# A fused two-layer kernel with its steps in other orders on four engines, and other places for filler matmuls

**Profiler page.** How to read it: one execution, slowest core, us unless ns; L and a number is a source line. 1 busy time by engine, 2 the same in 40 slices (tenths; PEclk the granted TensorE clock), 3 DMA queues, 4 the chain that set the end, 5 groups by cost and what they waited for, 6 DMA issues and landing times.

```text
span 314.2 us, 6661 instructions; the slowest of 8 cores (312.0 to 314.2 us)
## 1 busy us (share of the span) xinstructions
PE 296.5 (94%) x2474; PEld 236.9 (75%) x2474; DVE 205.4 (65%) x625; ACT 175.3 (56%) x384; POOL 99.8 (32%) x245
## 2 busy tenths in 40 slices
PE   6989998999999999999999998999989889999995
PEld 4889996999755554464699986999888756656695
DVE  2776478344798965673387458444999946637785
ACT  3535523334746477579964533325434698897731
POOL 4020127501300114326601032630246488364000
PEclk9799997999999999999999999999999999999999
DMA  7993000000000000000000000000000000000001
GB/s 137 332 316 147 3 0 3 0 2 1 2 0 0 0 2 2 1 0 2 2 3 0 2 0 2 0 3 1 2 0 3 1 2 0 2 2 1 2 19 51
DMA packets 2048, 8.24 MB, mean 26 GB/s; under 512 B 224, under 2 KB 992, under 8 KB 1760
## 3 DMA queue, kind: packets, MB, share of 16 engines
q1 hardware_dynamic: 2016, 7.81, 8.3%
HBM read 7.28 MB, written 0.52 MB: 25 GB/s over the span
## 4 chain that ended last, share of the span: by engine, by line
PE 66%; DVE 19%; ACT 7%; issue 3%; POOL 3%; DVEq 0%; ACTq 0%; POOLq 0%
PE psum L566 7%; PE psum L569 6%; PE psum L567 6%; PE psum L669 6%; PE psum L680 6%; DVE big_r L1598 5%; PE psum L786 4%; PE psum L915 3%; PE psum L554 3%; PE psum L750 3%; PE psum L923 3%; PE psum L770 3%; PE psum L898 3%; PE psum L546 2%; PE psum L839 2%
## 5 line engine op out<-in xcount | busy, mean ns | idle before, releaser
L1598 DVE TENSOR_REDUCE big_r<-psum 128x4 fp32r<-128x1024 f32 x32 | 37.6, 1221 | 11.7 <-PE psum L757 11.6
L566 PE MATMUL psum<-big_r,rW_halves 128*128 128x256 f32 x128 | 37.1, 290 | 0.8 <-DVE rW_halves L1438 0.8
L1231 POOL TENSOR_TENSOR rstd<-var_eps,minus_half 128x2 f32<-128x2 f32 (+1 forms) x24 | 18.0, 753 | 56.4 <-DVE var_eps L1381 56.3
L569 PE MATMUL psum<-big_r,rW_halves 128*128 128x256 f32 x128 | 35.8, 280 | 0.0
L567 PE MATMUL psum<-big_r,rW_halves 128*128 128x256 f32 x128 | 35.8, 279 | 0.0
L1088 ACT ACTIVATE hid<-psum 128x1024 f32<-128x1024 f32 x24 | 24.3, 1039 | 3.4 <-PE psum L770 3.1
L566 PEld LDWEIGHTS psum<-big_r,rW_halves 128*128 128x128 f32 x128 | 24.0, 188 | 2.7 <-issue 1.6
L567 PEld LDWEIGHTS psum<-big_r,rW_halves 128*128 128x128 f32 x128 | 24.1, 188 | 0.0
L750 PE MATMUL psum<-kT_r,qT_r 128*128 128x512 f32 x64 | 22.9, 440 | 1.2 <-ACT kT_r L1152 0.6
L569 PEld LDWEIGHTS psum<-big_r,rW_halves 128*128 128x128 f32 x128 | 24.0, 188 | 0.0
L1042 ACT ACTIVATE hid<-psum,w_small 128x160 f32<-128x160 f32 x32 | 10.0, 394 | 21.5 <-PE psum L669 21.5
(11 more groups left out here) (214 smaller groups left out, 792.6 us busy)
## 6 DMA issues: line engine op xcount, KB each, us to landing
w_expert<-w_expert_dram SPq DMA_DIRECT2D x2, 2048.0 KB, 18.5
kT<-w_router_dram SPq DMA_DIRECT2D x2, 512.0 KB, 8.9
qT<-w_quantised_dram SPq DMA_DIRECT2D x1, 576.0 KB, 22.6
w_dense<-w_dense_dram SPq DMA_DIRECT2D x1, 544.0 KB, 22.1
out_dram<-x SPq DMA_DIRECT2D x4, 128.0 KB, 2.2
x<-x_dram SPq DMA_DIRECT2D x1, 384.0 KB, 5.6
kT<-w_router_dram SPq DMA_DIRECT2D x1, 256.0 KB, 3.7
x<-x_dram SPq DMA_DIRECT2D x1, 128.0 KB, 2.7
```

The lines of the kernel that those rows point to most:

```text
L566: pe.matmul(o, weights[0], high, start=start, stop=False)
L569: return pe.matmul(o, weights[0], low, start=False, stop=stop)
L1231: pool.tensor_tensor(rstd[s][:, 0:rows, :], var_eps[s][:, 0:rows, :], minus_half[:, 0:rows, :], ALU.pow) \
L1598: dve.tensor_reduce(qs[s][:, t, 4 * m:4 * m + 4, USED:USED + 1], cols("row_max", s, n, 0, 0, 2 * PSF).rearrange("p (g k) -> p g k", g=KV), ...
```

**Timings so far.**

| | before |
|---|---|
| time, median of 3 runs | 317.15 us (316.54 to 347.91) |
| profiled execution: time | 315.98 us |
| profiled execution: span of core 4, the slowest | 314.2 us, granted clock 0.988 |
| spans of the other seven cores | 312.0 to 312.6 us, granted clock 0.993 to 0.998 |
| TensorE matmuls busy | 296.5 us (94%) |
| VectorE / ScalarE / GpSimd busy | 205.4 / 175.3 / 99.8 us |
| share of TensorE, VectorE, ScalarE in the chain that ended last | 66%, 19%, 7% |

**Computes.**

```python
x = x + 0.5 * _L0_ffn_ref(_layernorm(x), ...)   # router MLP, top 2 of 8 experts, capacity 40 per sequence
x = x + _L0_attn_ref(_layernorm(x), ...)        # windowed softmax attention, 16 query heads, 4 key heads
x = x + 0.5 * _L0_ffn_ref(_layernorm(x), ...)
x = x + 0.5 * _L1_ffn_ref(_layernorm(x), ...)   # silu(gate) * up, dequantised weights
x = x + _L1_attn_ref(x, ...)                    # tanh-gated attention, 16 heads, unit-length q and k
x = x + 0.5 * _L1_ffn_ref(_layernorm(x), ...)

# the router inside _L0_ffn_ref, before experts are picked
h = jax.nn.relu(x @ rW1 + rb1)
h = jax.nn.relu(h @ rW2 + rb2)
scales = jax.nn.softmax(h @ rW3 + rb3, axis=-1)
topk_scales, topk_experts = jax.lax.top_k(scales, k)
```

**Modification.** All four strings of `ORDER` get other orders of the same steps; no step is added or dropped, and the order of steps within a stream stays. `EXTRA` puts 18 instead of 10 matmuls of constants ahead of stream 1's first `norm_t`, drops the 5 ahead of stream 0's first `router2`, and adds 1 ahead of stream 1's second `dispatch` and 2 ahead of its first `stack1_t`: 21 instead of 15.

```diff
--- before.py
+++ after.py
@@ -95,24 +95,24 @@
 
 
 ORDER = {
-    "tensor": ("0000010001111031333311203322221323013210322321212032555555555560280237109012053100001201000231101011"
-               "0111321320e12330e211fe0330ee01ff10e323eef11f331f23223ff302103h23h013h22gh32gh32gh32g102ghhg2000031gg"
-               "0231111302120310333312333222213103202301223212302125555555555761801202191113010003012132223333101111"
-               "1012311f31ff11f000001f0001fe02ffe00e32333330e3350eh33he03h1eeh33h20222223h22hhg22g02gg22g312ggg11132"
-               "00010233322232"),
-    "scalar": ("0400004140001111035133332011322224321233312223011023255555556028371550090121212300031301011000110111"
-               "0331352032313223232320232000021003111121030333323131322221013322225023011322555555555761802191113000"
-               "012132223331101013113100111000102533002303303303223323222202222111130002333222"),
-    "gpsimd": ("01c320b312abda0c123a02bc1dd3000110010010111133323032232323221232103d2b01a23a1021b3c01b1c302ad03dac3b"
-               "220cd132"),
-    "vector": ("0040110000442103320111100333334112313342222213004203132120312213220341525555555555680020072290111330"
-               "0001210230001131111113222332333233322201000011100003121111330023012312033333132222213302022301031231"
-               "2231202515255553555557681101012901112101000132030321322233310313111130220300000233333312210202222001"
-               "03133123111232000201233322232"),
+    "tensor": ("0000010031102333113012231322313103102123022312203212555555555560280193250701031000120021003201110102"
+               "130e10113e212130311e023f10ef01f23e01fe3333efe1223213ff302f3201h210323ghh32gh0132ggh223hgh20001hggg03"
+               "2011310231013213133230332332212013210231223022312205555555555671081202130111001950301213223233310111"
+               "10112311f13f1f1f0000110ff00ff2003ee233300e33030ee33he31hheh0322e3322202h322hhh22gg3122gg22gg0113gg12"
+               "30100230222323"),
+    "scalar": ("4005000441003110233131332201331121240331222221130022355555556502891530700112213200300315101101001011"
+               "0313321320213233203222320003210011312100133313213232023332011322225213321020555555567155802130111009"
+               "012135223233110011311130011110020330200303033320233323222212222011313000322223"),
+    "gpsimd": ("031201ba32d0cd123caa0c213dbb000110110100011133223032233322132232031202a13bb1c02ca1301b1a30203dddc3c2"
+               "ba20d132"),
+    "vector": ("0004103001044021323010123331133012231344223110014123203223122301212023554555555555680090220720121131"
+               "3000100320030111121311122332323333322201000101100010032111331103230221333310232332312221010132232310"
+               "2232202031555555555556718100120120111001910213030321322333210313111130220300000233333231212202220103"
+               "10313301123123201200230222323"),
 }
 
 AT_START = 11
-EXTRA = {("norm_t", 1, 0): 10, ("router2", 0, 0): 5}
+EXTRA = {("norm_t", 1, 0): 18, ("dispatch", 1, 1): 1, ("stack1_t", 1, 0): 2}
 
 ON_TENSOR = {"norm_t", "router1", "router2", "logits", "logits_sum", "prefix", "dispatch", "experts", "share_t", "slots",
              "combine", "qkv", "stack_t", "row_max", "context_t", "heads_t", "project", "gate_up", "down", "norm_t2",
```

**Outcome.** The kernel now needs 0.66% less time.

The changed kernel takes 314.91 us, the median of 21 runs, against 316.18 us of the kernel before in as many. The ratio is 0.9934 with a 95% interval of 0.9911 to 0.9956: faster by 0.4 to 0.9%, within the 2% forecast. In some executions of either kernel the cores of one die ran at a lower clock and took several us longer; the ratio leaves these out and the medians do not, which is why the two differ. The profiled execution took 313.53 us.

What follows compares the result with a forecast made beforehand. The prediction took TensorE to set the time, busy 296.5 of 314.2 us. From 317.15 us it added 0.5 for filler, took off 1.0 for the clock and 1.0 for better fitting steps: 315.7 us, between 312.5 and 319.0.

Steps and rivals of the forecast that it cites:

- The orders, put at 1.0 us as a guess: Windowed attention and last stages: better fitting steps win 1.0 us of the 17.7 us of TensorE idle time.
- The bound of 17.7 us of idle time: Whole kernel: TensorE's matmuls are busy 296.5 of 314.2 us, so all reordering can win at most the remaining 17.7 us.
- The filler, put at 0.5 us of cost: Mainly the start, also dispatch and first stacking: the changed filler matmuls cost 0.5 us in all.
- TensorE's 0.81 us wait for the split weights: Start, second router layer: waits 0.81 us for its second half of split weights; three more filler matmuls end there, leaving about 0.1 us.
- The clock, put at a gain of 1.0 us: First dispatches, core 4: the new order may avoid its clock dip; half of its 2.0 us longer span, 1.0 us.
- The way to end slower, stalls of 1.2 us in the attention stages: Attention stages: steps ahead of their data stall TensorE; three stalls and a staying dip give about 321.3 us; slower chance 0.06.

**Why the prediction was right in the sum and wrong in its terms.**

I had forecast 315.7 us, in a range of 312.5 to 319.0, and faster within 2%. The time is 314.91 us. **The main cause of the gain is the order of steps, in the stages from the first experts on and behind the last matmul, and not the filler.** With the new orders and the old filler, a core whose clock does not fall took 141.5 us from the first expert stage to the second and 113.0 us from there to the last matmul, as in the changed kernel; before it was 142.1 and 114.0. With the old orders and the new filler it stayed at 142.1 and 114.0, and the kernel took 319.73 us, 0.9% slower than before.

That the sum came out is in part luck. It started from 317.15 us, the median of three runs, and 21 runs of the same kernel gave 316.18 us. From there its terms moved the time by 1.45 us; the ratio of 0.9934 is 2.1 us. The term for the orders was too small, the cost put on the filler did not come, and the gain put on the clock did not come either, so the errors largely cancelled.

**The orders, put at 1.0 us as a guess: mis-sized.** Between stretches at full clock they brought 0.6 us from the first expert stage to the second, 1.1 from there to the last matmul, and 0.6 behind it (mean of eight cores): 2.3 us. Up to the first expert stage core 7 gained another 0.4 us, but it had run at a clock of 0.60 from 8 to 12 us before the change and at full clock after, so this part is not shown to be the orders'. A kernel with the same opening and four filler matmuls more at the second dispatches took 52.8 us up to there on average, and the kernel before, without its one core with a late fall, 52.8 as well. With only the orders of the last part put back, that part took 114.03 to 114.07 us again where the clock held, and the middle kept 141.43 to 141.52. Of the time behind the last matmul, 0.2 to 0.4 us were had in the old kernel as well by issuing the store of the stream that finishes first, first. Which single steps shorten the middle and the last part was not tried.

**The bound of 17.7 us of idle time: the wrong measure.** I took span less busy time of TensorE as all that reordering could win. That number went from 17.7 to 17.2 us on the slowest core. The gain stayed far below the bound, but a part of it did not come out of idle time. Core 7 in windows, before and after: up to the first expert stage, from there to the second, and on to the last matmul (span, then busy us and count of each engine, then the granted clock):

```profile
0.00:52.71 52.71, 47.61 (x350) 42.32 (x350) 34.54 (x131) 24.12 (x59) 14.31 (x41) 0.97 0.45 139
52.71:194.79 142.08, 137.10 (x1121) 102.47 (x1121) 91.92 (x242) 82.94 (x184) 38.62 (x83) 1.00 0.01 1
194.79:308.82 114.03, 109.60 (x1004) 90.30 (x1004) 78.84 (x252) 68.38 (x141) 46.96 (x123) 1.00 0.01 4
```

```profile
0.00:52.29 52.29, 46.55 (x353) 41.66 (x353) 35.73 (x135) 24.04 (x59) 12.37 (x34) 1.00 0.47 141
52.29:193.75 141.46, 136.94 (x1122) 103.06 (x1122) 93.17 (x246) 82.80 (x184) 38.74 (x82) 1.00 0.00 1
193.75:306.72 112.97, 108.78 (x1006) 90.61 (x1006) 76.88 (x243) 67.94 (x141) 48.07 (x131) 1.00 0.01 4
```

In the last two windows, at full clock in both kernels, the span fell by 1.7 us and the busy time by 1.0 us, with three filler matmuls more. (In the first window it fell by 1.1 us, but there the lower clock before the change stretched matmuls.) So part of the busy time had been waiting. A 128x256 matmul of the router has a duration of 0.28 us while the next starts 0.12 us after it, so a stall of up to 0.16 us between two of them can be hidden in the duration of the first. That the 1.0 us was made of such stalls is argued from these durations and was not counted. The Trainium skill, in "Perfetto Trace Analysis", section "Identifying the Most-Contended Engine", says that matmul busy share is not a good measure of how close a kernel is to roofline, as pipelined matmuls look smaller in a trace. This case agrees that the busy row is no measure of the work: 1.0 us less of it with no real work removed.

**The filler, put at 0.5 us of cost: mis-sized, and the chain missed.** I let 18 filler matmuls end in TensorE's 0.81 us wait for the split weights. But in ScalarE's old order the second half of that split stands behind a copy that waits for TensorE's transposes, which stand behind the filler. With the new filler alone TensorE then waited 1.97 us, and the experts started at 54.8 to 59.4 us. With two steps of ScalarE swapped the wait was 0.16 us and the kernel took 316.34 us, as before the change. In the changed kernel the split goes first, and no cost is seen: its ratio to the kernel before is 0.9934, and with the old filler 0.9963 (0.9931 to 0.9995); whether the filler even gains is open, as the intervals overlap. It may: of the eight cores in each profile, the clock fell early enough to stretch the middle to 142.6 us on four without the new filler, and on none with it. These two kernels differ in the filler at the start as well, so the one filler matmul among the second dispatches was not tried by itself.

**The clock, put at a gain of 1.0 us: not had.** The fall in the first dispatches, 2 us on one core of eight before, was not in the profile after. But there was another in its place, at 194 us on three of eight cores, for 1.65 us each (114.61 against 112.96 us in the last part). The slowest core sets the time, and it gained less than the others. Over 23 executions of the kernel before, the slowest core took 314.3 us and the quickest 311.5 in the median; over 18 of the changed kernel it was 312.7 and 309.4. The distance between them did not shrink. In 10 of those 18 the slowest core took 312.7 to 313.4 us, more than one fall of 1.65 us explains; where the rest was lost is not on record. Ahead of the fall at 194 us TensorE has less to do than before the change. Core 3, before, in the four us that lie as far ahead of the experts, and then after, with its longest wait there, for the dispatch matrix of the last stream:

```profile
189.10:193.10 4.00, 3.48 (x24) 2.45 (x23) 3.64 (x16) 1.49 (x5) 1.31 (x5) 1.00 0.00 0
```

```profile
188.00:192.00 4.00, 2.32 (x17) 1.96 (x16) 3.56 (x18) 1.49 (x5) 1.00 (x1) 1.00 0.02 4
```

```profile
192.01 0.42 PE L643 MATMUL psum<-hid_r 128*128 128x320 f32 x1 [1.13 <-DVE hid_r L1522]
```

This is not all that decides: all eight cores of the changed kernel were busy for only 2.3 to 2.8 us there, and five did not fall. With four more filler matmuls in that wait, TensorE was busy for 3.44 us there, no core fell at 194 us, and the time was 313.22 us, in four executions; its ratio of 0.9897 (0.9828 to 0.9966) overlaps with that of the changed kernel. The Trainium skill, in "TensorE: Matmul & The Clock Gate", section "What's actually happening", says that activity releases the clock's throttle; the run with four more filler matmuls agrees, with 3.44 us busy and no fall.

**The way to end slower, stalls of 1.2 us in the attention stages: not seen.** No core took longer than before between the two expert stages, and in the last part, which holds the second attention, only the three cores whose clock fell at its start did (114.6 against 114.0 us).

**What to carry to other kernels.**

Where engines run fixed orders, cut the span at points that every order shares, and compare the stretches in which the clock does not fall: here they repeat to 0.1 us, while run times spread by 3 us. Check every stretch for a fall, the opening too. Take a filler matmul's cost not from its duration but from who waits behind it on the other engines, and put it where TensorE waits shortly ahead of dense work. Span less busy time is no strict bound for what reordering can win, since waits can lie inside the busy row. Issue final stores in the order in which their data gets done.

**What the hardware showed that was not expected.**

- Where the clock falls moves with small changes, and it differs between cores that run the same program. With the old order in the last part two cores fell at 256 to 260 us, and one paid 3.7 us. The longest TensorE wait in the 14 us before was 0.54 us, the same as before the change at the same step, where no core fell. A short wait alone does not decide it; what does was not settled.
- Seven of eight cores before the change, and three of eight after, show a granted clock of 0.57 to 0.72 between 8 and 12 us. In the four us ahead, core 7 was busy for 2.23 us before the change, where it fell, and for 2.47 us after, where it did not. Such a fall costs little: cores with this one alone ended at 309.8 to 309.9 us after the change, those with none at 309.4 and 309.6.
- The first 11 filler matmuls ran slowly although the record grants them full clock. On core 7 after the change, the timeline of TensorE at the start:

```profile
1.06 4.74 PE L923 MATMUL psum<-ones_r 128*128 128x512 f32 x11 [1.06 <-POOL warm_in L1193]
5.64 0.38 PE L546 MATMUL psum<-ident,xn 128*128 128x128 f32 x2
...
9.06 4.30 PE L923 MATMUL psum<-ones_r 128*128 128x512 f32 x18
13.20 0.38 PE L546 MATMUL psum<-ident,xn 128*128 128x128 f32 x2
```

From start to start of the next work, 11 took 4.58 us, or 0.42 us each, and the 18 later ones 4.14 us, or 0.23 each. The ratio, 1.8, is near that of the two clock levels, so these rows fit half clock before any fall was recorded. The Trainium skill, in "TensorE: Matmul & The Clock Gate", section "Wait — 56ns, not 53.3ns?", gives 426.7 and 215.7 ns from start to start for 512 columns at the two levels; the rows agree within 8%.
